# Splitting projection weights ahead of the norms, with a third pair of buffers in two layers

## The chip, the cores and the metric

The kernel runs on one core of one Trainium2 chip. The metric is the device time in microseconds (us) of one execution. In the rows, PE is TensorE (PEld its weight loads), DVE is VectorE, ACT is ScalarE, POOL is GpSimd and SP is SyncE, whose queue issues the DMAs (SPq).

## The reference, cut to what matters

The program is a stack of four layers on x, 256 tokens by 768 features. Each layer runs a graph network over 4096 edges, a token mixer (an attention of some kind) and a feed-forward or second attention part, with a layer norm ahead of each. In outline:

```python
# layer 0: x = x + mix(norm(x)) + gnn(norm(x));  x = x + experts(norm(x))      8 experts, top 2, w1 768->384, w2 384->768
# layer 1: x = x + gcn(norm(x)) + mix(...);      h = norm(x); n = norm(h)*g1 + b1
#          q, k, v = n@Wq, n@Wk, n@Wv -> attention -> routed tokens, merged; n2 = norm(m)*g2 + b2; x = x + m + ffn(n2)
# layer 2: x = x + gat(norm(x)) + mix(...);      q, k, v = norm(x)@qkv; q, k normed per head; gates from norm(x)
# layer 3: x = x + gat(norm(x)) + mix(...);      q, k, v = norm(x)@Wqkv + adapters(norm(x)) -> attention -> x
```

Where a choice of expert, head or token depends on the values, the products have to be close to full single precision.

## The kernel before, in words

All activations of a stage fit in SBUF: an arena of 21 units (one unit is 128 partitions x 1536 words, a whole 256x768 activation), seven panel buffers of 1152 KB for weights, and eight PSUM banks. A weight panel is 768 rows by 384 columns, held as 128 x 2304.

**Lanes and stages.** The work is a list of stages, each with a generator per engine, a nominal time and marks (semaphore counts) that others wait on. Segments run one after the other. A segment has one lane (start, main, main1, main2, main3) or two lanes (graph and mix), which `side_by_side` (L251) merges on each engine: the lane whose nominal clock is lowest emits next. So each engine has one fixed order, and an instruction that waits holds whatever is behind it on its engine. SP runs, per segment, the small loads in stage order and the panel loads ahead of them by a nominal 12 us; a load waits until the earlier user of its buffer has freed it.

**Split weights.** The products whose result decides a choice are made of three single-pass matmuls instead of one full-precision matmul (`three_passes`, L339): high x high, low x high, high x low, where high is the value rounded to a shorter float and low the rest. `SplitPanel` (L275) makes the two parts of a weight panel: ACT copies the whole panel into the high buffer (L289, one instruction) and POOL subtracts it from the panel into the low buffer (L295, six instructions of 384 columns). `SplitBuffers` (L299) hands out pairs of buffers in turn; a panel that takes a used pair waits until PE has finished the panel that had it. `PanelParts` (L346) is a stage of no nominal time that does this for some panels. Layer 0's experts have three pairs in turn, laid over arena units 3 to 11. Layers 1 to 3 have two pairs, over units 14 to 19.

**The norm ahead of a product.** `TileNorm` (L782) follows the drains of the product before it: for each half row DVE takes statistics, then the variance goes to POOL, which raises it to the power -0.5 (L810), and DVE normalises each of the two token tiles (L842). `KeepWarm` (L2741) is a number of bf16 matmuls with no use of their result. `TurnTiles` (L855) transposes on PE (L882), two 128x128 blocks to a bank, six banks in all: t is the token tile, j the pair of feature chunks. ACT rounds each (L898), DVE copies it (L920, or the two affine instructions of L3193 and L3239 where there is a weight and a bias) and subtracts for the low part (L909), one turn behind the copy: copy 0, copy 1, low 0, copy 2, low 1 and so on.

**Order around the change.**

- Layer 0: the graph lane ends with the alpha product (`LinearFeatures`, drained by ACT, L2860), `GateMix` and `MixRest` (DVE L1412, L1413, L1447; ACT L1462), the reload of x (`x_back`, SP L2772) and `gnn_out`; the mix lane ends with `fc2` and `added0` (L3108). Then segment main has `t0` (norm and turn), the parts of three expert panels, the router's logits (L1716), the choice of two (L1684 to L1694 on DVE) and the experts. The nominal time at which `fc2` ends is 579.3; alpha's drains stand at 572.4, 574.9 and 577.5 in the same clock, and the first sigmoid of `MixRest` (L1462) at 581.0.
- Layer 1 (main1): two norms, KeepWarm of 20, `nT` (affine), then the parts of wq, wk and wv, two panels each, then q, k and v.
- Layer 2 (main2): norm, KeepWarm of 12, turn, parts of q, the logits, parts of k, the head gates on DVE, q, the head norm of q (DVE L2603 to L2610 with a power on POOL, L715), parts of v, KeepWarm of 30, k, the head norm of k, v, then the transposes of q and k (drained at L2839) and attention.
- Layer 3 (main3): norm, KeepWarm of 8, turn, parts of wq, a fetch of adapter weights, logits, choice, KeepWarm of 24, adapters, q, k, v, attention, output.

Of the kernel before, what the change touches and what calls it, by code (L numbers as in the profile page):

```python
# [7 lines left out]
ALU = mybir.AluOpType  # L8
# [7 lines left out]
P = 128  # L16
# [838 lines left out]
class TurnTiles(Stage):  # L855
# [3 lines left out]
    def __init__(self, lane, k, x, out, normed, affine=None, parts=None, after=()):  # L859
# [3 lines left out]
        self.turns = [(t, j, lane.tile("V")) for t in range(NT) for j in range(KC // 2)]  # L863
# [8 lines left out]
        self.done = self.copied[-1]  # L872
        self.split = self.split_off[-1] if parts else None

# [14 lines left out]
    def a(self, act):  # L889
        if self.parts:  # L890
            wait_all(act, self.after)
            for (t, j, tile), mark in zip(self.turns, self.rounded):
                if self.affine:
                    act.wait_ge(*tile.drained.at)
                else:
                    act.wait_ge(*tile.filled.at)
                x = self.turned(t, j, tile)
                act.activation(self.place(self.parts[0], t, j), x, ACT.Copy).then_inc(*mark.by)  # L898
                yield self.time / len(self.turns)
# [12 lines left out]
    def v(self, dve):  # L912
        for n, (t, j, tile) in enumerate(self.turns):
            dve.wait_ge(*(self.rounded[n] if self.parts and not self.affine else tile.filled).at)
            if self.affine:
                for i in range(2):
                    c = 2 * j + i
                    ins = self.affine(dve, c, self.out[:, c, t * P:(t + 1) * P], tile.ps[:, i * P:(i + 1) * P])
            else:
                ins = dve.tensor_copy(self.place(self.out, t, j), tile.ps[:, 0:2 * P].rearrange("p (c n) -> p c n", c=2))  # L920
            ins.then_inc(*self.copied[n].by)
            if self.parts and n:
                self.low(dve, n - 1)
            yield self.time / len(self.turns)
        if self.parts:
            self.low(dve, len(self.turns) - 1)
# [1937 lines left out]
def build(nc, x_in, src, dst, edge_type, panels, cols, rows, narrow, shorts, query_t, b2, rand, head_mats,  # L2864
          a_t, bm, bb, out, last_layer=3):
    with ExitStack() as ctx:
# [22 lines left out]
        with ExitStack() as over:  # L2889
# [216 lines left out]
        M.pace = 1.0  # L3106
# [147 lines left out]
        if last_layer >= 2:  # L3254
# [103 lines left out]
            for dst_, name, at in ((3, "l2_qb", 0), (4, "l2_kb", 2), (5, "l2_vb", 4)):  # L3358
# [3 lines left out]
                if dst_ == 4:  # L3362
                    KeepWarm(S, k, 30)
# [273 lines left out]
```

## Time and profile before

| | us |
|---|---|
| median of 3 runs | 1605.93 |
| lowest and highest of them | 1605.36, 1615.04 |
| the profiled execution | 1610.71 |
| its span on the core | 1608.9 |
| PE busy | 1456.1 (91% of the span) |
| DVE busy | 877.2 (55%) |
| POOL busy | 596.3 (37%) |
| ACT busy | 462.0 (29%) |

The profile is one execution. Its page gives busy times, the chain of waits that ended last and the costliest groups of instructions; the timeline gives single instructions with the idle time before them on their engine. A matmul's duration contains pipeline time, so the distance from one matmul's start to the next is what it costs. The mean granted clock of TensorE is 0.942 of full speed.

### The profile page before, as it was taken

How to read it: one execution, taken by the hardware profiler on the slowest of the kernel's cores; microseconds unless marked ns; L12 is line 12 of the kernel's file. 1: busy time of each engine (PE TensorE's matmuls, PEld its weight loads, DVE VectorE, ACT ScalarE, POOL GpSimd, SP SyncE). 2: the span in 40 equal slices, each digit the busy share in tenths (PEclk: the TensorE clock that was granted, in tenths of full speed). 3: DMA queues.
4: the chain of work that ended last, by engine and by line, in shares of the span. 5: the costliest groups of instructions: out<-in, count | busy, mean ns of one | idle time of the engine just before them, and what ended most of it. 6: DMA issues, size and time to landing. Idle time of an engine off the chain costs nothing.

```text
span 1608.9 us, 17108 instructions
## 1 busy us (share of the span) xinstructions
PE 1456.1 (91%) x6613; PEld 1074.9 (67%) x6613; DVE 877.2 (55%) x1495; ACT 462.0 (29%) x879; POOL 596.3 (37%) x373
## 2 busy tenths in 40 slices
PE   6998987899999999989999878889998889897998
PEld 3575654576778866679976747655666757565774
DVE  5542979993029999462335651572225773556214
ACT  1002654541037765145301022400121230241113
POOL 0000977780019899079700007300003840000443
PEclk9999998799999999979999588999998999999899
DMA  5324322323344436173313034014406101421400
GB/s 184 147 107 125 98 102 59 123 114 128 131 141 155 125 116 239 56 291 127 121 75 158 1 128 156 22 59 167 177 8 267 40 0 50 189 70 41 196 1 20
DMA packets 30481, 181.73 MB, mean 113 GB/s; under 512 B 4657, under 2 KB 5169, under 8 KB 13753
## 3 DMA queue, kind: packets, MB, share of 16 engines
q1 hardware_dynamic: 30400, 180.64, 31.1%
q8 instruction: 53, 0.87, 0.2%
q14 instruction: 28, 0.22, 0.0%
HBM read 167.25 MB, written 0.79 MB: 104 GB/s over the span
## 4 chain that ended last, share of the span: by engine, by line
PE 70%; DVE 19%; issue 4%; POOL 3%; ACT 2%; DMA 2%; SPq 1%; DVEq 0%; ACTq 0%; POOLq 0%
PE bank L555 17%; PE bank L426 10%; PE bank L526 5%; DVE arena L1349 4%; PE bank L341 4%; PE bank L342 4%; PE bank L343 4%; PE bank L1266 3%; PE bank L612 3%; DVE arena L1372 2%; PE bank L3006 2%; POOL later_weight_low L295 2%; PE bank L2155 1%; PE bank L1055 1%; PE bank L1952 1%
## 5 line engine op out<-in xcount | busy, mean ns | idle before, releaser
L1331 POOL TENSOR_TENSOR arena<-arena 128x1536 f32<-128x1536 f32 (+1 forms) x96 | 323.0, 3385 | 221.4 <-ACT arena L1301 220.7
L555 PE MATMUL bank<-panel,arena 128*128 128x384 f32 x1008 | 347.2, 493 | 2.1 <-DVE arena L920 1.2
L555 PEld LDWEIGHTS bank<-panel,arena 128*128 128x128 f32 x1008 | 192.1, 193 | 121.4 <-issue 6.0
L426 PE MATMUL bank<-arena,panel 128*128 128x256 f32 x1044 | 255.0, 389 | 7.2 <-DVE arena L3239 3.1
L1301 ACT ACTIVATE arena<-bank 128x512 f32<-128x512 f32 x384 | 203.5, 601 | 138.6 <-PE bank L1266 80.2
L426 PEld LDWEIGHTS bank<-arena,panel 128*128 128x128 f32 x1044 | 202.1, 195 | 43.7 <-DVE arena L3239 3.3
L1349 DVE TENSOR_REDUCE arena<-arena 128x32 f32<-128x2048 f32 x96 | 219.5, 2286 | 4.4 <-POOL arena L1331 1.0
L810 POOL TENSOR_TENSOR small_g<-small_g,exponents 128x1 f32<-128x1 f32 x18 | 10.1, 564 | 486.9 <-DVE small_g L832 486.9
L1266 PE MATMUL bank<-gate_pairs,gate_stack 128*128 128x512 f32 x384 | 157.5, 502 | 23.3 <-ACT arena L1301 13.3
L295 POOL TENSOR_TENSOR later_weight_low<-panel,later_weight_high 128x384 fp32r<-128x384 f32 x108 | 112.2, 1077 | 64.6 <-ACT later_weight_high L289 64.6
L1266 PEld LDWEIGHTS bank<-gate_pairs,gate_stack 128*128 128x128 f32 x384 | 75.0, 199 | 61.9 <-ACT arena L1301 16.9
L2814 DVE COPY arena<-bank 128x384 f32<-128x384 f32 x52 | 28.8, 556 | 139.6 <-PE bank L555 112.3
L295 POOL TENSOR_TENSOR weight_low<-panel,weight_high 128x384 fp32r<-128x384 f32 x96 | 98.9, 1066 | 11.8 <-ACT weight_high L289 11.8
L2860 ACT ACTIVATE arena<-bank,cols 128x256 f32<-128x256 f32 x45 | 21.2, 479 | 237.4 <-PE bank L3006 187.3
L1372 DVE TENSOR_TENSOR arena<-arena,bank 128x512 f32<-128x512 f32 (+1 forms) x96 | 71.9, 749 | 32.1 <-ACT arena L1301 31.1
L526 PE MATMUL bank<-panel,arena 128*128 128x384 f32 x240 | 78.6, 488 | 4.2 <-DVE arena L2511 2.3
L526 PEld LDWEIGHTS bank<-panel,arena 128*128 128x128 f32 x240 | 45.3, 190 | 37.0 <-DVE arena L2511 3.1
L2853 DVE TENSOR_TENSOR arena<-bank,arena 128x384 f32<-128x384 f32 x44 | 24.4, 555 | 82.1 <-PE bank L526 47.4
L612 PE MATMUL bank<-panel,arena 128*128 128x384 f32 x192 | 66.8, 496 | 0.6 <-ACT arena L2860 0.6
L289 ACT ACTIVATE later_weight_high<-panel 128x2304 fp32r<-128x2304 f32 x18 | 38.0, 2128 | 99.1 <-PE bank L343 54.2
L2008 POOL TENSOR_TENSOR arena<-arena,small_m 128x512 f32<-128x512 f32 x36 | 37.3, 1039 | 53.5 <-DVE small_m L1995 34.0
L341 PE MATMUL bank<-later_input_high,later_weight_high 128*128 128x256 f32 x144 | 43.4, 301 | 13.9 <-issue 12.2
(386 smaller groups left out, 2325.2 us busy)
## 6 DMA issues: line engine op xcount, KB each, us to landing
panel<-in_panels SPq DMA_DIRECT2D x128, 1152.0 KB, 6.8
row_pair<-in_rows SPq DMA_DIRECT2D x14, 384.0 KB, 6.0
row<-in_rows SPq DMA_DIRECT2D x13, 384.0 KB, 5.6
gate_stack<-query_high SPq DMA_DIRECT2D x32, 96.0 KB, 2.2
gate_stack<-query_low SPq DMA_DIRECT2D x32, 96.0 KB, 2.1
gate_stack<-node_high SPq DMA_DIRECT2D x16, 192.0 KB, 2.7
gate_stack<-node_low SPq DMA_DIRECT2D x16, 192.0 KB, 3.2
arena<-in_x SPq DMA_DIRECT2D x2, 768.0 KB, 4.4
```

Source lines behind the costliest of these rows:

```text
L295: ins = pool.tensor_tensor(self.low[:, cut], self.load.ap[:, cut], self.high[:, cut], ALU.subtract)
L341: pe.matmul(ps, still[0], moving[0], start=start, stop=False)
L342: pe.matmul(ps, still[0], moving[1], start=False, stop=False)
L426: mm = pe.matmul(ps, w[:, c, o * P:(o + 1) * P], x[:, c, :], start=start, stop=stop)
L526: mm = pe.matmul(tiles[t].ps[:, 0:COLS], x[:, c, t * P:(t + 1) * P], w[:, c, :], start=(c == 0), stop=(c == KC - 1))
L555: mm = pe.matmul(ps, x[:, c, t * P:(t + 1) * P], w[:, c, :], start=start, stop=stop)
L612: mm = pe.matmul(tile.ps[:, 0:COLS], self.x[:, c, t * P:(t + 1) * P], w[:, c, :], start=(c == 0), stop=(c == KC - 1))
L1266: pe.matmul(tile.ps, self.stacks[b % 2][:, h, c * P:(c + 1) * P], self.pairs[:, n * 512:(n + 1) * 512], start=True, stop=True).then_inc(*t ...
L1301: act.activation(z[:, n * NB // 2:(n + 1) * NB // 2, h * LH:(h + 1) * LH], tile.ps.rearrange("p (n l) -> p n l", l=LH), ACT.Tanh, scale=0. ...
L1331: pool.tensor_tensor(z, z, q, ALU.mult).then_inc(*self.multiplied[i].by)
L1349: dve.tensor_reduce(self.out[:, c, b * NB:(b + 1) * NB], z, AX.X, ALU.add).then_inc(*self.summed[i].by)
L1372: self.lane.step("V", dve, dve.tensor_tensor(z, z, q, ALU.mult))
```

## The change

It has five parts.

1. **Layer 0.** The parts of the first two expert panels move out of main to the end of the mix lane, behind `fc2`, in the order of pairs 1, 2, 0; KeepWarm in `t0` goes from 8 to 18 matmuls.
2. **Layers 1, 2 and 3.** The first panel of q is split ahead of the norm, the second one behind the norm's stage and ahead of KeepWarm and the turn. KeepWarm goes from 20 to 26 in layer 1 and from 8 to 12 in layer 3.
3. **Third pair.** Layers 1 and 2 take three pairs in turn; the third lies over units 9 to 11. Layer 3 keeps two. The KeepWarm of 30 in layer 2 is dropped.
4. **TurnTiles.** With an affine norm, ACT does the middle pair of chunks (j = 1) in each token tile instead of DVE; this holds for layer 1's `nT` and for `n2T`.
5. **Order on DVE in TurnTiles.** All three copies of a token tile, then its three lows.

```diff
 class TurnTiles(Stage):
-        self.turns = [(t, j, lane.tile("V")) for t in range(NT) for j in range(KC // 2)]
+        self.turns = [(t, j, lane.tile(self.who(j))) for t in range(NT) for j in range(KC // 2)]
...
+        self.every = [self.copied[-2], self.copied[-1]] if affine else [self.done]
+    def who(self, j):
+        return "A" if self.affine and j == 1 else "V"
+    def copy(self, eng, t, j, tile):
...
+            if self.who(j) == "A":
+                ins = eng.activation(dst, ps, ACT.Identity, bias=b, scale=w)
+            else:
+                ins = eng.tensor_scalar(dst, ps, w, b, ALU.mult, ALU.add)
     def a(self, act):
         if self.parts:
             wait_all(act, self.after)
...
+        for n, (t, j, tile) in enumerate(self.turns):
+            if self.who(j) == "A":
+                act.wait_ge(*tile.filled.at)
+                self.copy(act, t, j, tile).then_inc(*self.copied[n].by)
+            if self.parts:
+                act.wait_ge(*(tile.drained if self.affine else tile.filled).at)
+                act.activation(self.place(self.parts[0], t, j), self.turned(t, j, tile), ACT.Copy).then_inc(
+                    *self.rounded[n].by)
     def v(self, dve):
...
+        for t in range(NT):
+            turns = [(n, j, tile) for n, (t_, j, tile) in enumerate(self.turns) if t_ == t]
+            for n, j, tile in turns:
+                if self.who(j) == "V":
+                    dve.wait_ge(*(self.rounded[n] if self.parts and not self.affine else tile.filled).at)
+                    self.copy(dve, t, j, tile).then_inc(*self.copied[n].by)
+                yield self.time / len(self.turns)
+            if self.parts:
+                for n, j, tile in turns:
+                    self.low(dve, n)
...
-            rounded("before_unit_14", 12 * UNIT)
-            later_buffers = SplitBuffers([(rounded(f"later_weight_high{i}", 6 * COLS),
-                                           rounded(f"later_weight_low{i}", 6 * COLS)) for i in range(2)])
+            rounded("before_unit_9", 7 * UNIT)
+            spare_pair = rounded("later_weight_high2", 6 * COLS), rounded("later_weight_low2", 6 * COLS)
+            rounded("before_unit_14", 2 * UNIT)
...
+            later_buffers, last_buffers = SplitBuffers(later_pairs + [spare_pair]), SplitBuffers(later_pairs)
...
         M.pace = 1.0
+        expert_buffers = SplitBuffers([weight_parts[i] for i in (1, 2, 0)])
+        first_experts = PanelParts(M, k, [PANELS["l0_w1"], PANELS["l0_w1"] + 1], expert_buffers,
+                                   after=[gates[1].done]).parts
         Idle(M, G.time() - gnn_out.time - 6.0 - M.time())
...
-        def norm_by_tiles(producer, warm, parts=None, after=(), tiles_apart=True, out=XN):
+        def norm_by_tiles(producer, warm, parts=None, after=(), tiles_apart=True, out=XN, second=None):
             n = TileNorm(S, k, X, out, 1e-5, small_g, producer=producer, tiles_apart=tiles_apart)
+            if second:
+                second()
             KeepWarm(S, k, warm)
...
-        t0 = norm_by_tiles(gnn_out, 8, input_chunks, [gnn_out.done], tiles_apart=False)
+        t0 = norm_by_tiles(gnn_out, 18, input_chunks, [gnn_out.done], tiles_apart=False)
+        first_experts = first_experts + PanelParts(S, k, [PANELS["l0_w2"]], expert_buffers, after=[gnn_out.done]).parts
...
+            qkv1 = PanelParts(S, k, [PANELS["l1_wq"]], later_buffers, after=[codes.done, codes.done_too]).parts
             hid = TileNorm(S, k, X, tok(3), 1e-5, small_g, producer=mix1)
             nrm = TileNorm(S, k, tok(3), tok(4), 1e-5, small_g, ready=hid.normed)
-            KeepWarm(S, k, 20)
+            qkv1 = qkv1 + PanelParts(S, k, [PANELS["l1_wq"] + 1], later_buffers, after=[mix1.done]).parts
+            KeepWarm(S, k, 26)
             nT = TurnTiles(S, k, tok(4), fea(5), nrm.normed,
...
             f1 = LinearFeatures(S, k, [(PANELS["l1_f1"], fea(14))], 3, act_col(k, f1T, ACT.Gelu, "l1_bf1"), "A",
-                                after=[n2T.done])
+                                after=n2T.every)
...
-            t2b = norm_by_tiles(g2, 12, later_parts, [g2.done], out=tok(3))
-            qkv2 = PanelParts(S, k, [PANELS["l2_qkv"] + i for i in range(2)], later_buffers, after=[both.done]).parts
+            qkv2 = list(PanelParts(S, k, [PANELS["l2_qkv"]], later_buffers, after=[att.done]).parts)
+            def second2():
+                qkv2.extend(PanelParts(S, k, [PANELS["l2_qkv"] + 1], later_buffers, after=[both.done]).parts)
+            t2b = norm_by_tiles(g2, 12, later_parts, [g2.done], out=tok(3), second=second2)
...
-                if dst_ == 4:
-                    KeepWarm(S, k, 30)
...
-            t3b = norm_by_tiles(mix3, 8, later_parts, [mix3.done], out=tok(4))
+            qkv3 = list(PanelParts(S, k, [PANELS["l3_wq"]], last_buffers, after=[poly.done]).parts)
+            def second3():
+                qkv3.extend(PanelParts(S, k, [PANELS["l3_wq"] + 1], last_buffers, after=[mix3.done]).parts)
+            t3b = norm_by_tiles(mix3, 12, later_parts, [mix3.done], out=tok(4), second=second3)
```

## Rows read from the trace of the kernel before

**Rows 1.** The page, chain that ended last: share of the span by engine.
```profile
PE 70%; DVE 19%; issue 4%; POOL 3%; ACT 2%; DMA 2%; SPq 1%; DVEq 0%; ACTq 0%; POOLq 0%
```

**Rows 2.** Timeline, end of layer 0's lanes: start, us, engine, line, count, [idle <-releaser].
```profile
669.83 1.21 ACT L2860 ACTIVATE arena<-bank,cols 128x256 f32<-128x256 f32 x3
673.53 1.75 DVE L3108 TENSOR_TENSOR arena<-arena 128x1536 f32<-128x1536 f32 x1
...
675.66 0.42 DVE L1412 TENSOR_TENSOR arena<-arena 128x256 f32<-128x256 f32 x1
...
677.13 0.42 DVE L1447 TENSOR_TENSOR arena<-bank,arena 128x256 f32<-128x256 f32 x1 [0.59 <-PE bank L426]
...
678.71 0.42 DVE L1413 TENSOR_TENSOR arena<-arena 128x256 f32<-128x256 f32 x1
...
682.82 0.55 POOL L810 TENSOR_TENSOR small_g<-small_g,exponents 128x1 f32<-128x1 f32 x1 [38.43 <-DVE small_g L832]
```

**Rows 3.** Timeline, layer 0 from the normalised tile to the first expert.
```profile
687.86 6.14 ACT L289 ACTIVATE weight_high<-panel 128x2304 fp32r<-128x2304 f32 x3
...
689.44 5.29 PE L1716 MATMUL bank<-narrow,arena 128*128 128x8 f32 x24 [1.90 <-DVE arena L920]
...
690.12 26.81 POOL L295 TENSOR_TENSOR weight_low<-panel,weight_high 128x384 fp32r<-128x384 f32 x27 [4.89 <-ACT weight_high L289]
...
696.00 0.55 PE L341 MATMUL bank<-input_high,weight_high 128*128 128x256 f32 x1 [1.27 <-DVE arena L1725]
```

**Rows 4.** Single lines of DVE, whole run: ns min/median/max, first and last start.
```profile
L1343 DVE TENSOR_TENSOR query_low<-arena,query_high x6: 881/3410/4170, 190.3 to 592.0; 128x768 fp32r<-128x768 f32 x6
L1687 DVE TENSOR_TENSOR arena<-arena,rank x6: 175/548/946, 697.9 to 1499.8; 128x16 f32<-128x16 f32 x4, 128x20 f32<-128x20 f32 x2
```

**Rows 5.** Timeline, DVE in layer 2's head norms.
```profile
1258.61 2.50 DVE L2605 TENSOR_TENSOR arena<-arena,small_g 128x1536 f32<-128x1536 f32 x1
...
1273.31 1.95 DVE L2843 TENSOR_TENSOR arena<-bank,row_pair 128x384 f32<-128x384 f32 x4
```

**Rows 6.** Timeline, layer 1 from the last normalised tile to q.
```profile
956.07 1.37 DVE L3193 TENSOR_SCALAR arena<-bank,cols 128x128 f32<-128x128 f32 x4
...
961.81 0.42 DVE L909 TENSOR_TENSOR later_input_low<-arena,later_input_high 128x256 fp32r<-128x256 f32 x1 [0.15 <-ACT later_input_high L898]
963.96 11.52 POOL L295 TENSOR_TENSOR later_weight_low<-panel,later_weight_high 128x384 fp32r<-128x384 f32 x12 [8.64 <-ACT later_weight_high L289]
...
969.82 0.55 PE L341 MATMUL bank<-later_input_high,later_weight_high 128*128 128x256 f32 x1 [12.19 <-issue]
```

**Rows 7.** Waits of PE, 963 to 1017: us in total, times, longest.
```profile
PE bank L341 <- POOL later_weight_low L295: 3.4, 2, 1.7
```

**Rows 8.** Timeline, the second affine turn of layer 1.
```profile
1078.13 3.92 DVE L3239 TENSOR_SCALAR arena<-bank,cols 128x128 f32<-128x128 f32 x12
...
1082.10 2.50 PE L426 MATMUL bank<-arena,panel 128*128 128x256 f32 x5 [3.08 <-DVE arena L3239]
```

**Rows 9.** Timeline, layer 2: POOL's queue, the fillers, the turned q and k.
```profile
1240.12 0.66 PE L341 MATMUL bank<-later_weight_high,later_input_high 128*128 128x384 f32 x1 [1.52 <-issue]
...
1255.09 6.65 PE L2755 MATMUL bank<-iota,ident 128*128 128x512 bf16 x30
1257.55 8.86 POOL L295 TENSOR_TENSOR later_weight_low<-panel,later_weight_high 128x384 fp32r<-128x384 f32 x6 [0.39 <-ACT later_weight_high L289]
1266.52 4.17 POOL L715 TENSOR_TENSOR small_g<-small_g,exponents 128x24 f32<-128x24 f32 x1
1270.65 16.15 POOL L295 TENSOR_TENSOR later_weight_low<-panel,later_weight_high 128x384 fp32r<-128x384 f32 x12
...
1294.63 5.51 DVE L2839 TENSOR_SCALAR arena<-bank,cols 128x256 f32<-128x256 f32 x12
```

**Rows 10.** Windows: span, us, PE, PEld, DVE, ACT, POOL busy (count), PEclk, DMA, GB/s.
```profile
970.00:975.50 5.50, 5.50 (x26) 5.50 (x27) 0.48 (x1) 0.00 (x0) 5.48 (x6) 0.50 0.77 286
```

**Rows 11.** Timeline, layer 3: the fillers ahead of the adapters.
```profile
1492.86 7.81 PE L2755 MATMUL bank<-iota,ident 128*128 128x512 bf16 x24
```

More of the change, by code:

```diff
@@ L872, in __init__ @@
         self.done = self.copied[-1]
+        self.every = [self.copied[-2], self.copied[-1]] if affine else [self.done]
         self.split = self.split_off[-1] if parts else None
+    def who(self, j):
+        return "A" if self.affine and j == 1 else "V"
+    def copy(self, eng, t, j, tile):
+        if not self.affine:
+            return eng.tensor_copy(self.place(self.out, t, j), self.turned(t, j, tile))
+        weight, bias = self.affine
+        for i in range(2):
+            c = 2 * j + i
+            dst, ps = self.out[:, c, t * P:(t + 1) * P], tile.ps[:, i * P:(i + 1) * P]
+            w, b = self.k.col(weight, c), self.k.col(bias, c)
+            if self.who(j) == "A":
+                ins = eng.activation(dst, ps, ACT.Identity, bias=b, scale=w)
+            else:
+                ins = eng.tensor_scalar(dst, ps, w, b, ALU.mult, ALU.add)
+        return ins
     def t(self, pe):
@@ L891, in a @@
             wait_all(act, self.after)
[L892 to L899, printed above, removed]
+        for n, (t, j, tile) in enumerate(self.turns):
[7 more added lines that the diff above has]
+            yield self.time / len(self.turns)
     def turned(self, t, j, tile):
@@ L912, in v @@
     def v(self, dve):
[L913 to L926, printed above, removed]
+        for t in range(NT):
[4 more added lines that the diff above has]
+                    self.copy(dve, t, j, tile).then_inc(*self.copied[n].by)
+                yield self.time / len(self.turns)
+            if self.parts:
+                for n, j, tile in turns:
+                    self.low(dve, n)
 class Graph(Stage):
@@ L2892, in build @@
             later_low = rounded("later_input_low", UNIT)
[L2893 to L2895 removed]
+            rounded("before_unit_9", 7 * UNIT)
+            spare_pair = rounded("later_weight_high2", 6 * COLS), rounded("later_weight_low2", 6 * COLS)
+            rounded("before_unit_14", 2 * UNIT)
+            later_pairs = [(rounded(f"later_weight_high{i}", 6 * COLS), rounded(f"later_weight_low{i}", 6 * COLS))
+                           for i in range(2)]
+            later_buffers, last_buffers = SplitBuffers(later_pairs + [spare_pair]), SplitBuffers(later_pairs)
             later_high = rounded("later_input_high", UNIT)
@@ L3487, in build @@
             qkv3 = qkv3 + PanelParts(S, k, [PANELS[name] + i for name in ("l3_wk", "l3_wv") for i in range(2)],
-                                     later_buffers).parts
+                                     last_buffers).parts
             q3 = LinearFeatures(S, k, [(PANELS["l3_wq"], later_parts)], KC, plus_col_scaled(k, fea(3), "l3_bqk", DH ** -0.5), "V",
```

12 lines of the change are left out of this document (2 added, 10 removed).

## The prediction

> **What bounds the kernel now.** I read the chain of waits first: 70% of it is TensorE, 19% VectorE, 3% GpSimd [rows 1]. So an edit is worth what it takes out of TensorE's idle stretches, or out of the VectorE and GpSimd work that fills them. The timeline then shows five such places. In layer 0 the last mixes on VectorE (six instructions of L1412 and L1413, first and last shown) release the output transposes [rows 2], and the first expert matmul comes 1.27 us after the logits end [rows 3]. In layer 1 TensorE is idle for 12.19 us, until the low part of wq is there [rows 6], and waits twice more for low parts, 3.4 us together [rows 7]. `n2T` ends on twelve affine instructions of VectorE [rows 8]. In layer 2 GpSimd's queue is full from 1257.55 to 1290.9: a split, the power of q's head norm, two splits, the power of k's [rows 9]. In layer 3 fillers run up to the adapters [rows 11].
>
> **Unit prices.** The high part of a panel costs ScalarE 6.14 / 3 = 2.05 us, the low part GpSimd 26.81 / 27 = 0.99 us an instruction, six of them 5.9 us [rows 3]. A layer's first q group of 54 three-pass matmuls has 0.213 us from start to start at the lower of TensorE's two clocks (1.2 GHz, granted 0.50) in 970.0 to 975.5: 5.50 us for 26 [rows 10].
>
> What a split costs VectorE beside it: L2605, 128x1536 with two SBUF inputs, took 2.50 us beside splits [rows 5], L3108 of the same shape 1.75 us with GpSimd idle [rows 2], so 0.75 us more. L1687, a tiny one, took 0.175 alone and up to 0.946 beside them [rows 4]. L1343 has a minimum of 0.88 and a median of 3.41 us [rows 4], in a stretch where GpSimd's instructions are long. That is a wait for the GpSimd instruction in flight: half of one, 0.5 us, for a lone VectorE instruction, nearly all, 0.9 us, for one right behind another. But L2843, which reads PSUM and one SBUF input, took 1.95 / 4 = 0.49 us beside splits [rows 5]: nothing extra. For instructions that the change newly puts beside a split, the price is bounded by 0 (as L2843) and 0.95 (as L1687); I take 0.5 and 0.9 by what stands in front. The Trainium skill (GPSIMD Engine Reference, section 8, Key points) says that GpSimd shares its SBUF interfaces with VectorE, and that instructions with two SBUF inputs or in a two-port mode contend. By that rule the sums below hold with the sign that they have; without it they would be those of the first rival. The rows here agree, 2.50 against 1.75 us and 0.49 us.
>
> **Layer 0: +3.4 us.** In ScalarE's order the two high parts come behind alpha's last drain (nominal 577.5) and ahead of the first sigmoid (581.0), since `fc2` ends at 579.3. So they start at 671.0 [rows 2] and end at 675.2; the first sigmoid, due at 673.6, runs at 675.2, which its mix at 675.66 hides. The panels' loads go out as `fc2` frees its buffers, at some 651 and 660, and `x_back`, which SP issued at 640.3, now comes behind them; it has until 673.5, and I cost it at nothing (if it came late, each us is a us). GpSimd subtracts from 673.1, twelve instructions. Beside them on VectorE stand L3108 and the six mixes [rows 2]: 0.6 + 0.5 + 0.9, less the 0.59 us that VectorE waited at 677.13 anyway, then 0.5 + 3 x 0.9: together 4.6 us. GpSimd, held up in turn (0.3 for each mix, 1.7 for L3108), ends at 673.1 + 12 x 0.96 + 3.5 = 688.1; the power of the norm, which ran at 682.82, is queued behind it, against 687.5 by VectorE's delay alone: 0.6 more. So the normalised tiles come 5.0 us late. Against that: the last copy is one low earlier on VectorE, -0.33, and the 1.27 us between logits and experts go, since both parts are long ready: 5.0 - 0.3 - 1.3 = +3.4. Ten more fillers (2.2 us at 6.65 / 30 [rows 9]) run while TensorE waits for the norm. Ends: -1.6 with no contention, +6 with every wait at 0.95. The splits' lead of two panels is worth nothing later: TensorE has no idle time in the steady loop over experts.
>
> **Layer 1: -8.5 us.** wq's first low part is made at 934 to 940, beside an output product that TensorE bounds: hidden. The second one starts behind the norm's last power at 955.3 and runs to 962. The turn begins as before at 956.07, or half a us later by contention with the last normalise. VectorE's affine work falls from 12 instructions to 8 (0.33 us each, [rows 6]), but its six lows have two SBUF inputs: three of them beside the split, 3 x 0.9. Copies and lows: 956.6 + 1.3, lows to 961.8, copies to 963.1, then ScalarE's rounding and the last low: 964.7, where it was 962.2 [rows 6]. TensorE starts at 964.7 and not at 969.82: -5.1 (ends: -7.5 at 962.3 without contention, -3.8). It starts at the lower clock as before, since it is idle for 7 us first. Then wk's first part takes the free third pair at 964.2, long before it is due at 980; wk's second and both of wv are due 4 us or more after they are ready. So the 3.4 us of [rows 7] go.
>
> **n2T: -1.3 us.** Four of twelve instructions of 0.33 us go to ScalarE, which is idle [rows 8]. Ends -1.5 and -0.8, if ScalarE ends last.
>
> **Layer 2: -1.5 us.** q's first part is made at 1212 to 1220 under the graph's product, the second at 1230 to 1236 beside the turn, whose instructions read PSUM: hidden, but for 0.5 us on the last normalise. Logits 0.3 us earlier by the order of copies; then q's product follows at once, and the 1.52 us ahead of it go [rows 9]: it ends at 1253.7 instead of 1255.0. Beside k's splits (1243 to 1255, since their third pair is free) now stands the choice of heads, 22 small instructions, which ran mostly free. At a total of 0.6 us each they end near 1255.5, with the four drains at 1257.5: q's head norm starts 1.6 us later than at 1255.9. It then runs free of splits, 7.5 us instead of 10.5, and asks for its power at 1265.0, not 1266.5. Behind it on GpSimd stand both splits of wv, 16.15 us [rows 9], as before: the third pair can't bring them forward past that power. So L2839 starts at 1293.1 instead of 1294.63: -1.5. TensorE, without its 6.65 us of fillers, is idle for 10 us before wv and starts it at the lower clock, some 2.5 us lost, which ends at 1291.7, just inside. Ends: -4.4 (head gates not delayed) and +2.5 (all 16 of them that contend at 0.95, and v late).
>
> **Layer 3: -0.2 us.** The choice of experts runs free of splits and ends 3.8 us earlier, but the fillers end at 1500.67 [rows 11] and bound it. ScalarE's second high part holds the rounding up by 0.7 us, and the new order on VectorE gives back as much. Ends -3 and +1.
>
> **The sum.** 3.4 - 8.5 - 1.3 - 1.5 - 0.2 = -8.1 us. The profiled execution took 1610.7 us (span 1608.9), 4.8 above the median of 1605.9; the sum is a difference, so it comes off the median: 1597.8, I say 1598. With the ends that are likely together (a -5 to +5 us around the sum), 1593 to 1603 is this case's own range.
>
> **The rivals.**
>
> - *The splits cost VectorE nothing in these places* (0.20). For: PSUM-reading work isn't slowed, and GpSimd may lose the race for each turn. Against: 2.50 against 1.75 us. Then layer 0 is -1.6 - 0.3, layer 1 -7.5 - 3.4, n2T -1.3, layer 2 -4.4, layer 3 -0.2: -18.7, 1587.
> - *TensorE's clock stays high* (0.08). The longer fillers bridge the norms, and the first products of layers 0 and 1 run at 2.4 GHz: at 0.119 instead of 0.213 us, 27 and 15 matmuls, -4, and the 24 logits some -2.5: 1591. Against: in both layers 2 us or more of idle time remain behind them.
> - *The norm's power waits behind the subtractions in layer 0* (0.10), the slower side. If every subtraction there stretches to 8.86 / 6 = 1.48 us [rows 9], GpSimd ends at 673.1 + 17.8 = 690.9, and power, tiles and experts come 7.9 us late or, with the statistics of VectorE contending too (12 x 0.5), 14; less 1.6 that is +12. Layer 1 in the same way -5, layer 2 +2.5, n2T -1.3: +8, 1614. It decides where layers 0 and 2 together lose more than the 9.8 us that layer 1 and n2T give.
> - *The third pair does nothing* (0.07): the parts are ready and TensorE waits for something else, so the 3.4 us of layer 1 stay: 1601.
>
> The forecast has 0.55. The range 1587 to 1606 reaches to the first rival's time and to the forecast's upper ends together. About 1%, 16 us, is what a measurement can tell from no change. Faster than 1590: most of the first rival and a third of the second, 0.18; slower than 1622: 0.03; within: 0.79.
>
> **What would show it.** In the profile after: L1412 and L1413 near 1 us each with GpSimd busy from 673, and L810 after 686 (layer 0); the first q matmul of layer 1 some 7 us after the turn begins, and no wait of L341 for a low part; L2605 at 1.75 us; wv's twelve subtractions still behind L715. Wrong would be: mixes at 0.42 us beside splits, or a TensorE that waits in layer 1 until 968 for q.

## The result

The changed kernel takes 1606.3 us (median of 20 runs, 1604.7 to 1608.4). The kernel before, timed beside it 20 times, takes 1609.1 (1605.0 to 1615.0). The ratio is 0.9979, 95% interval 0.9969 to 0.9988: 3 us less, a difference that can be measured, but 0.2% and not the 0.5% that was forecast. Two things came apart. The base, 1605.9, was a median of three executions and lay 3.2 us under that of twenty: two of the three are among the eight fastest of the twenty, and that was chance. And the sum of -8.1 us became -2.8.

The profiled execution has a span of 1606.0 us (1608.9 before) at a granted clock of 0.939. The page's chain of waits (shares of the span) differs from [rows 1] by a point or two, GpSimd's share above all, so it doesn't tell what happened:

```profile
PE 71%; DVE 19%; issue 4%; ACT 2%; DMA 2%; POOL 1%; SPq 1%; DVEq 0%; ACTq 0%; POOLq 0%
```

What can is the same instruction looked up in both traces. Most source lines behind 880 are 15 to 25 higher in the changed kernel: L3129 is L3108 of before, L1427 and L1428 are L1412 and L1413, L1462 on VectorE is L1447, L1731 is L1716, L1967 is L1952, L928 is L909. The copy L920 is now L881, and the affine instructions of L3193 are L890 (VectorE) and L888 (ScalarE). This execution was already 0.53 us late where nothing had changed yet (L3129 at 674.06, its twin at 673.53 [rows 2]), and that is taken off layer 0 below.

**Layer 0** in the timeline of VectorE and GpSimd (start, us, engine, line):

```profile
674.06 2.28 DVE L3129 TENSOR_TENSOR arena<-arena 128x1536 f32<-128x1536 f32 x1
676.37 0.42 DVE L1462 TENSOR_TENSOR arena<-bank,arena 128x256 f32<-128x256 f32 x1
676.71 0.76 DVE L1427 TENSOR_TENSOR arena<-arena 128x256 f32<-128x256 f32 x1
677.51 1.11 DVE L1428 TENSOR_TENSOR arena<-arena 128x256 f32<-128x256 f32 x1
...
682.05 1.10 DVE L1428 TENSOR_TENSOR arena<-arena 128x256 f32<-128x256 f32 x1
```
```profile
673.72 14.11 POOL L295 TENSOR_TENSOR weight_low<-panel,weight_high 128x384 fp32r<-128x384 f32 x12 [28.81 <-ACT weight_high L289]
687.79 1.30 POOL L810 TENSOR_TENSOR small_g<-small_g,exponents 128x1 f32<-128x1 f32 x2
```

Each mix takes 0.76 to 1.21 us where [rows 2] has 0.42, while L1462, which reads PSUM, keeps its 0.42. The first power of the norm waits for the twelfth subtraction (its input was ready at 686.75), and the second runs behind the first. On TensorE:

```profile
693.25 5.29 PE L1731 MATMUL bank<-narrow,arena 128*128 128x8 f32 x24 [2.52 <-DVE arena L881]
698.40 0.56 PE L341 MATMUL bank<-input_high,weight_high 128*128 128x256 f32 x1
```

The logits start 3.81 us later than in [rows 3], the first expert matmul follows them at once and is 2.40 us later: +1.9 net.

**Layer 1, the turn and q:**

```profile
960.19 1.36 DVE L890 TENSOR_SCALAR arena<-bank,cols 128x128 f32<-128x128 f32 x4
...
966.78 0.76 DVE L928 TENSOR_TENSOR later_input_low<-arena,later_input_high 128x256 fp32r<-128x256 f32 x2 [0.66 <-ACT later_input_high L916]
...
967.59 0.58 PE L341 MATMUL bank<-later_input_high,later_weight_high 128*128 128x256 f32 x1 [6.51 <-DVE later_input_low L928]
```

TensorE now waits for the turned input and not for the weights, 6.51 us where [rows 6] has 12.19. The kernel came into this layer 3.46 us late, and q starts 2.23 us early: -5.7. The waits of [rows 7] for low parts are gone, 3.4 us. The first matmuls behind q, k and v, and the next eight of the same line, stand in the changed kernel and in the one before at

```profile
1009.34 2.00 PE L1967 MATMUL bank<-arena 64*128 64x256 f32 x16 [0.81 <-DVE arena L2858]
1014.62 2.08 PE L1967 MATMUL bank<-arena 64*128 64x256 f32 x8
```
```profile
1016.09 2.00 PE L1952 MATMUL bank<-arena 64*128 64x256 f32 x16 [0.81 <-DVE arena L2843]
1020.99 1.13 PE L1952 MATMUL bank<-arena 64*128 64x256 f32 x8
```

So behind v the kernel stands 6.75 us ahead: -10.2 for the layer. The second pair of rows shows what comes next: the granted clock is at its lower level (1.2 GHz) from 1014 to 1017 in the changed kernel alone (its mean from 1010 to 1020 is 0.83, and 1.00 over the same work before), and the same eight matmuls take 2.08 us for 1.13. Behind that stretch the lead is 5.17.

**n2T, layers 2 and 3:**

```profile
1072.95 2.64 DVE L890 TENSOR_SCALAR arena<-bank,cols 128x128 f32<-128x128 f32 x8
...
1075.69 0.77 PE L426 MATMUL bank<-arena,panel 128*128 128x256 f32 x1 [1.85 <-issue]
...
1259.31 4.16 POOL L715 TENSOR_TENSOR small_g<-small_g,exponents 128x24 f32<-128x24 f32 x1 [8.70 <-DVE small_g L2623]
1263.44 16.12 POOL L295 TENSOR_TENSOR later_weight_low<-panel,later_weight_high 128x384 fp32r<-128x384 f32 x12
...
1270.81 0.66 PE L341 MATMUL bank<-later_weight_high,later_input_high 128*128 128x384 f32 x1 [9.66 <-issue]
...
1458.62 18.57 PE L526 MATMUL bank<-panel,arena 128*128 128x384 f32 x48 [2.31 <-DVE arena L2526]
...
1496.54 2.92 PE L2650 MATMUL bank<-row_pair,arena 128*128 128x128 f32 x24 [1.26 <-issue]
...
1500.70 0.37 PE L341 MATMUL bank<-later_input_high,later_weight_high 128*128 128x256 f32 x1
```

L426 is 6.41 us ahead of [rows 8], where the kernel was 4.96 ahead at the fillers of that norm: -1.45. L715 and v's twelve subtractions behind it are 7.2 us ahead of [rows 9], where the kernel came in 6.3 ahead: -0.9. In layer 3 the adapters (L2650) now wait 1.26 us. Their weights are asked for at 1480.92, behind four panels, and the matmuls start 15.6 us later; before it was 16.3 us, with no wait. In both traces a load in that place takes about 16 us to land. The first q matmul is 4.5 us ahead, where the end of the mixing product was 3.9 ahead: -0.6.

These five add up to 1.9 - 10.2 - 1.45 - 0.9 - 0.6 = -11.25 us. But the span is only 2.9 shorter: 8.4 us went in between, in code that the change doesn't touch. The largest piece, 3.0, is at the row of L526 above, the third mixing product. Before, it was

```profile
1465.52 15.75 PE L526 MATMUL bank<-panel,arena 128*128 128x384 f32 x48 [2.31 <-DVE arena L2511]
```

Then its matmuls started 0.32 us apart; here the first eight start 0.64 us apart. The granted clock is at its lower level from 1454 to 1464; before, it was from 1460 to 1464, over the last polynomial output and the idle time ahead of the product. Two more pieces are of the same kind, 1.6 us at the stretch of 1014 to 1017 and 1.6 at one of 1567 to 1570, neither of which the trace of before has. These three are 6.2 of the 8.4 us. The rest is small: 0.5 at the start, 1.1 from 698 to 932, and 0.6 in three pieces between 1017 and 1448. Other low stretches cancel: the one at 717 to 724 lies over the matmuls that 713 to 720 had before, 881 to 884 costs what 812 to 815 did, and 1099 to 1103 costs 1.7 us where before lost 1.6 more at 1081 to 1088. The product lost 2.8 us for 5.7 us of low clock inside it, which is half. The Trainium skill (TensorE: Matmul & The Clock Gate, section Terms) puts the price of low clock at its time by the share that isn't granted, half of it here; the trace agrees.

### The profile page after: what moved, and what is told of

Same layout as the page of the kernel before. It is cut to its first block, busy times and chain, and to the rows that moved or that the text cites. A ratio compares the mean times of both kernels' runs of the same rounds, so it can differ in the third digit from the quotient of the medians.

```text
span 1606.0 us, 17079 instructions
## 1 busy us (share of the span) xinstructions
PE 1460.0 (91%) x6590; PEld 1080.1 (67%) x6603; DVE 875.5 (55%) x1487; ACT 464.7 (29%) x887; POOL 595.4 (37%) x373
## 4 chain that ended last, share of the span: by engine, by line
PE 71%; DVE 19%; issue 4%; ACT 2%; DMA 2%; POOL 1%; SPq 1%; DVEq 0%; ACTq 0%; POOLq 0%
PE bank L555 17%; PE bank L426 10%; PE bank L526 5%; DVE arena L1364 4%; PE bank L341 4%; PE bank L342 4%; PE bank L343 4%; PE bank L1281 3%; PE bank L612 3%; DVE arena L1387 2%; PE bank L3024 2%; PE bank L2170 1%; PE bank L1070 1%; PE bank L1967 1%; PE bank L1988 1%
## 5 line engine op out<-in xcount | busy, mean ns | idle before, releaser
L426 PE MATMUL bank<-arena,panel 128*128 128x256 f32 x1044 | 252.5, 386 | 6.0 <-DMA panel<-in_panels 2.4
L426 PEld LDWEIGHTS bank<-arena,panel 128*128 128x128 f32 x1044 | 200.4, 194 | 41.6 <-issue 3.4
L526 PE MATMUL bank<-panel,arena 128*128 128x384 f32 x240 | 81.4, 501 | 4.2 <-DVE arena L2526 2.3
L526 PEld LDWEIGHTS bank<-panel,arena 128*128 128x128 f32 x240 | 46.6, 196 | 38.5 <-DVE arena L2526 3.1
L2034 ACT ACTIVATE arena<-bank,small_m 128x256 f32<-128x256 f32 x72 | 33.3, 469 | 95.6 <-DVE small_m L2005 83.1
## 6 DMA issues: line engine op xcount, KB each, us to landing
row_pair<-in_rows SPq DMA_DIRECT2D x14, 384.0 KB, 10.3
```

Source lines behind the costliest of these rows:

```text
L426: mm = pe.matmul(ps, w[:, c, o * P:(o + 1) * P], x[:, c, :], start=start, stop=stop)
L526: mm = pe.matmul(tiles[t].ps[:, 0:COLS], x[:, c, t * P:(t + 1) * P], w[:, c, :], start=(c == 0), stop=(c == KC - 1))
```

## The experiments

The runs came in four sets, each on one chip beside the kernel before, so across sets the ratios compare better than the medians. after_again, no_l0 and warm_mix3 are one set. "Clock part" is (1 - granted clock) x span, so half of the time at the lower level: what this would cost if TensorE were always busy. "Rest" is the time less that. It is an index: low clock in idle time costs nothing, and the granted clock is recorded to 0.001, which is 1.6 us of span. All are medians; the kernel before had 1610.4 to 1611.1 in the later sets.

| kernel | us (lowest to highest) | ratio to before, 95% | clock part | rest |
|---|---|---|---|---|
| before, 18 runs | 1609.6 (1605.2 to 1614.9) | | 90.0 | 1519.2 |
| changed (after_again) | 1606.6 (1602.6 to 1608.7) | 0.9978, 0.9965 to 0.9990 | 97.9 | 1508.3 |
| no_l0 | 1591.1 (1585.7 to 1594.8) | 0.9886, 0.9865 to 0.9906 | 86.6 | 1504.8 |
| no_l0_again | 1593.2 (1588.0 to 1597.0) | 0.9898, 0.9881 to 0.9916 | 90.7 | 1503.2 |
| warm_mix3 | 1602.9 (1601.7 to 1604.9) | 0.9960, 0.9945 to 0.9976 | 92.9 | 1510.0 |
| no_l0_delay | 1598.8 (1596.9 to 1603.3) | 0.9929, 0.9910 to 0.9948 | 95.1 | 1504.8 |
| no_l0_delay1 | 1593.2 (1590.5 to 1598.2) | 0.9894, 0.9872 to 0.9916 | 84.3 | 1509.4 |
| after_delay | 1600.1 (1594.8 to 1605.3) | 0.9935, 0.9914 to 0.9956 | 89.5 | 1510.1 |
| before_delay | 1613.1 (1610.9 to 1615.5) | 1.0017, 1.0006 to 1.0029 | 95.1 | 1519.1 |
| only_l0 | 1615.3 (1613.7 to 1618.0) | 1.0029, 1.0017 to 1.0040 | 95.2 | 1520.8 |
| two_pairs | 1602.5 (1599.3 to 1605.4) | 0.9947, 0.9929 to 0.9966 | 90.5 | 1512.2 |
| no_l0_kw30 | 1593.9 (1591.7 to 1595.9) | 0.9894, 0.9873 to 0.9915 | 84.4 | 1509.8 |
| no_l0_kw18 | 1595.5 (1588.8 to 1601.9) | 0.9899, 0.9872 to 0.9926 | 87.7 | 1506.9 |
| l0_one | 1603.0 (1598.2 to 1604.0) | 0.9945, 0.9926 to 0.9964 | 94.5 | 1507.6 |
| no_l0_l3 | 1592.8 (1585.7 to 1597.3) | 0.9886, 0.9860 to 0.9911 | 86.7 | 1506.7 |
| no_l0_warm | 1592.8 (1590.1 to 1593.7) | 0.9889, 0.9872 to 0.9906 | 85.9 | 1506.1 |

### Do the low stretches repeat?

Edit: none, both kernels again.

> The kernel before, unchanged, for a second trace of it. Theory A (the clock's low stretches follow from the order and spacing of the work, and repeat): the same low stretches within 3.5 us, among them one of 3 us at 1460 and none that covers the third mixing product (L526 at 1465 to 1481), whose matmuls start 0.31 us apart at full clock and 0.64 at half. Theory B (they fall by chance in each execution): short low stretches move or come and go, and the span differs from 1608.9 by 2 us or more with the same order of work.

> The changed kernel, unchanged, for a second trace and time. Theory A: again a low stretch of 10 us from about 1454 to 1464 over the first eight matmuls of the third mixing product, which costs 3.3 us against the kernel before; ratio 0.998. Theory B: that stretch is 3 to 4 us or gone in this execution, the product takes 15.7 us and not 18.6, and the other places of low clock differ as well.

These traces behaved nearly as theory A says. The changed kernel's second trace has its low stretches within 1 us of the first, 1455 to 1465 among them; before has again 1458 to 1462, ahead of the product, and lacks only the stretch at 17 to 23. That is not the whole of it, though. The times of single executions spread by 6 to 10 us, and those of the kernel before fall into groups: near 1605.5 us the granted clock is 0.946 or 0.947, above 1613 it is 0.939 to 0.942. So the code alone does not fix the stretches. The Trainium skill (TensorE: Matmul & The Clock Gate, Part 1) says that one kernel can meet the gate at another phase in each execution. The spread and the stretch at 17 to 23 agree, and so do two traces of the next section.

### Layer 0's part undone

```diff
-        expert_buffers = SplitBuffers([weight_parts[i] for i in (1, 2, 0)])
-        first_experts = PanelParts(M, k, [PANELS["l0_w1"], PANELS["l0_w1"] + 1], expert_buffers,
-                                   after=[gates[1].done]).parts
...
-        t0 = norm_by_tiles(gnn_out, 18, input_chunks, [gnn_out.done], tiles_apart=False)
-        first_experts = first_experts + PanelParts(S, k, [PANELS["l0_w2"]], expert_buffers, after=[gnn_out.done]).parts
+        t0 = norm_by_tiles(gnn_out, 8, input_chunks, [gnn_out.done], tiles_apart=False)
+        expert_buffers = SplitBuffers(weight_parts)
+        first_experts = PanelParts(S, k, [PANELS["l0_w1"], PANELS["l0_w1"] + 1, PANELS["l0_w2"]], expert_buffers,
+                                   after=[gnn_out.done]).parts
```

> The changed kernel with the first layer's part alone undone (both panels split behind the norm, eight fillers). Theory 1 (the early split costs what the trace shows): 1.9 to 3.4 us less than the changed kernel, 1603 to 1604.5 on the scale of 1606.3; mixes at 0.42 us, first expert matmul with about 1.3 us of idle time ahead of it. Theory 2 (the clock decides): the shift of 2 to 3 us moves the low stretches behind it, so the difference to the changed kernel is anything from -6 to +3 us and its place is not layer 0. Theory 3 (the early split pays): slower than the changed kernel by 1 us or more.

> The changed kernel without its first-layer part, unchanged, for a second trace: the first one was the fastest of its six executions (1585.7, 162 us of low clock; the slowest 1594.8, 178 to 182). If its executions share one pattern of low stretches up to 890 and part behind it by chance: a median of 1590 to 1593 again, and a trace that has no low stretch at 713 to 724, 1075 to 1103 or 1341 to 1379, whatever its time. If the first trace was a stroke of luck that the others don't share, some of these are there.

15.5 and 13 us less than the changed kernel, far beyond what the delay in its trace (+1.9, or 3.3 at the logits) can give; theory 1 falls as it stood. Theory 2 has the place right and the size wrong: it allowed 6 us. The difference is spread over the whole kernel, and 2 us or more of it lie ahead of any change: the traces of no_l0 are 2.1 and 2.6 us ahead of the changed kernel's at 600 us, where all three run the same code. Windows of TensorE in the changed kernel (stretch, us, busy, count, granted clock, DMA share, GB/s):

```profile
700.00:740.00 40.00, 39.45 (x245) 0.88 0.33 119
1060.00:1130.00 70.00, 64.39 (x221) 0.95 0.32 116
1340.00:1400.00 60.00, 53.36 (x236) 0.91 0.36 131
1440.00:1480.00 40.00, 34.87 (x168) 0.87 0.03 6
```

and in the second trace of no_l0:

```profile
700.00:740.00 40.00, 39.45 (x276) 1.00 0.49 178
1060.00:1130.00 70.00, 63.97 (x228) 1.00 0.41 155
1340.00:1400.00 60.00, 53.69 (x229) 1.00 0.39 145
```

From 700 to 740 both run the same expert matmuls with TensorE always busy, and one does 276 of them, the other 245. Its low stretches at 717, 1075, 1099, 1341 and 1372 are missing. The first trace has none of them either, but both were the fastest executions of their sets. A third look at the same code is in the trace of no_l0_warm (below), whose edit acts only in layer 3, behind 1400. It took 1593.5 us:

```profile
700.00:740.00 40.00, 39.45 (x256) 0.91 0.44 160
1060.00:1130.00 70.00, 64.37 (x230) 1.00 0.42 158
1340.00:1400.00 60.00, 55.37 (x244) 1.00 0.35 132
```

So the stretch in the first window (713 to 720 here) comes and goes between executions of one code, and the kernel before has it too. The other four are missing in all three traces. Why they come with layer 0's part is open.

### The delay alone

```diff
-        added0 = Vector(M, lambda dve, step: dve.tensor_tensor(X, X, tok(e_), ALU.add), after=[fc2.done, x_back])
+        def add0(dve, step):
+            step(dve.tensor_tensor(X, X, tok(e_), ALU.add))
+            step(dve.tensor_scalar(X, X, 1.0, None, ALU.mult))
+            step(dve.tensor_scalar(X, X, 1.0, None, ALU.mult))
+            return dve.tensor_scalar(X, X, 1.0, None, ALU.mult)
+
+        added0 = Vector(M, add0, after=[fc2.done, x_back])
```

This was put into no_l0 (and with one pass instead of three), into the changed kernel and into the kernel before.

> The changed kernel without its first-layer part (1591 in the last set, the changed one 1606), plus a pure delay where the early split stood: three more passes of VectorE over X at about 0.95 us each, behind one another ahead of the last mixes, so the norm comes 2.3 to 2.8 us later and nothing else changes. Theory 1 (the early split itself costs the 15 us, somewhere that the trace hides): 1593 to 1594. Theory 2 (the split's cost is the delay of 2 to 4 us, and the rest is low clock, which falls on other work once everything behind layer 0 is shifted): clearly more than the delay, 1597 to 1607, with about 190 us of low clock (0.94) where the kernel without the delay had 162 to 182 (0.943 to 0.949).

> As the kernel with the pure delay in layer 0, with one extra pass of VectorE over X (0.95 us, of which 0.59 fall into a wait) in place of three. The kernel without delay took 1591.1, with three passes 1598.8. If a delay costs its length: 1591.5 to 1592. If the cost comes from the low stretches of the clock that a shift brings on or leaves out, it need not lie between the two in proportion: 1593 to 1599 where the seven low us at 717 and those behind them are already there, near 1591 where they are not; the sum of the low stretches says which.

> The kernel before, with three extra passes of VectorE over X (0.95 us each) ahead of the last mixes and nothing of the change: a delay of 2.3 to 2.8 us in layer 0. If a shift there costs more than its length in any kernel, as in the changed one without its first-layer part (+7.7): 1614 to 1618. If the kernel before already has the low stretches that a shift brings on (713 to 720 and 1376 to 1383 are in its traces): its length, 1612 to 1613.

> The changed kernel with the same three passes. They stand beside the early subtractions, whose contention then meets fewer of the mixes, so the net delay is between 1 and 2.8 us. If a delay costs its length: 1607 to 1609. If low stretches come and go with the shift: outside that, 1600 to 1604 where those over busy work (717, 1075, 1099, 1454) move off it, up to 1613 where more come.

No split is early in no_l0_delay. Its three passes take 0.96 us each, and the first expert matmul comes 1.8 us later than in no_l0 (all such delays are net of how far apart the two traces are at 600 us). What they cost is 7.7 us by the medians of two sets, 6.9 by the ratios against no_l0 and 5.0 against no_l0_again, whose interval overlaps (0.9881 to 0.9916 against 0.9910 to 0.9948). So it is likely more than its length, as theory 2 has it, and not certain. Its low stretches are the changed kernel's, 716 to 723, 1074 to 1078, 1098 to 1102 and 1340 to 1344 among them:

```profile
700.00:740.00 40.00, 39.45 (x248) 0.89 0.46 166
1060.00:1130.00 70.00, 64.49 (x222) 0.95 0.33 121
1340.00:1400.00 60.00, 55.51 (x256) 0.97 0.35 132
```

With one pass nothing can be measured (0.9894, between the ratios of no_l0 and no_l0_again). The kernel before pays 2.4, the delay's length: it has the stretch at 713 with and without. The clearest is after_delay. Beside the early subtractions each added pass takes longer, and they delay the first expert matmul by 5.0 us, where 1 to 2.8 were expected:

```profile
674.26 1.64 DVE L3131 TENSOR_SCALAR arena<-arena 128x1536 f32<-128x1536 f32 x1
```

And yet the kernel is 7 us faster than the changed one by its ratio, 6.5 by the medians, and the intervals lie apart (its trace is of its fastest execution, 1594.8).

```profile
700.00:740.00 40.00, 39.45 (x244) 0.86 0.30 105
1060.00:1130.00 70.00, 64.37 (x230) 1.00 0.34 129
1340.00:1400.00 60.00, 55.73 (x252) 0.97 0.35 132
```

Its stretches at 1075 and 1099 are gone, and each matmul there that took 0.63 and 0.85 us takes 0.38 and 0.49. No reading in which work takes the time that it takes explains a gain from a delay. What is not shown is which moment decides; that was not tried.

### Layer 0's part alone, and half of it

only_l0 is the kernel before with layer 0's part put in, the lines that no_l0 takes out. l0_one is the changed kernel with one early panel:

```diff
-        first_experts = PanelParts(M, k, [PANELS["l0_w1"], PANELS["l0_w1"] + 1], expert_buffers,
+        first_experts = PanelParts(M, k, [PANELS["l0_w1"]], expert_buffers,
...
-        first_experts = first_experts + PanelParts(S, k, [PANELS["l0_w2"]], expert_buffers, after=[gnn_out.done]).parts
+        first_experts = first_experts + PanelParts(S, k, [PANELS["l0_w1"] + 1, PANELS["l0_w2"]], expert_buffers, after=[gnn_out.done]).parts
```

> The kernel before with the first layer's part alone (both panels split ahead of fc2's end, 18 fillers). By the forecast's step +3.4 us: 1613. By the trace of the changed kernel (+1.9 net at the first expert matmul) 1611.5. If the clock's low stretches move as they did in the changed kernel: up to 1620. If the early split pays: below 1609.

> The changed kernel with only one of the two expert panels split early. By the trace, six subtractions (5.9 us from 673.7) stand beside the X pass and three of the mixes, so VectorE's delay is 2.3 us in place of 4.0, the norm's power waits for nothing on GpSimd, and the 1.3 us ahead of the first expert matmul still go: first expert matmul 1.7 us earlier than in the changed kernel, near the place it has without the early split. By time at equal clock 1.7 us below the changed kernel, 1604.5; if the shift matters as much as in the kernels with the pure delay, anywhere between 1591 and 1605; if the contention were not what delays, same as changed, 1606.

only_l0 is 4.7 us slower by its ratio, and its interval, 2.7 to 6.4 us, holds the +3.4 of the step; of its medians the rest is up 1.6 us and the clock part 1.9 (93.3 for the kernel before in that set). With one panel, the trace has the power of the norm at once behind VectorE and the last mix at 0.43 us, since GpSimd is done; the first expert matmul comes 0.7 us earlier than in the changed kernel, net of the start, and not 1.7. 3.6 us are measured by the medians and 5.3 by the ratios, again more than the place gives.

### The third pair, the fillers, layer 3

two_pairs is the changed kernel with `SplitBuffers(later_pairs)` in place of the three; no_l0_kw30 is no_l0 with `KeepWarm(S, k, 30)` back ahead of wv; no_l0_kw18 has 18 fillers in layer 0; no_l0_l3 has layer 3's part undone too.

> The changed kernel with two pairs of buffers in layers 1 and 2 in place of three, the same instructions in the same order. By the forecast's step the two waits for low parts in layer 1 come back: 3 to 3.5 us more in the trace there (two idle times of 1.7 us ahead of a matmul group, released by a subtraction of GpSimd), and k's splits in layer 2 start when q's product ends, some 3 us later. Time 1609 to 1610 if the clock stays as it is. Rival: with q's product 2 us earlier the parts are late in other places: no idle time comes back and the time stays at 1606.

> The changed kernel without its first-layer part and with the 30 fillers ahead of wv in layer 2 back. Theory 1 (the fillers keep the clock up over wv's product and the attention behind it, both of which stood in low stretches of 10 us at 1250 to 1260 and 1278 to 1288 in the trace without them): 3 to 6 us less, 1585 to 1588. Theory 2 (as forecast: what the low clock costs in wv's product ends inside the wait for VectorE): same within 1 us, 1590 to 1592, or 0.5 us more if the fillers end after the split.

> The changed kernel without its early split in layer 0, but with its 18 fillers ahead of the turn in place of 8. Forecast's view: they run while TensorE waits for the norm, cost nothing and gain nothing, 1591. If they hold the clock up over the turn, the 24 logits (5.29 us at half clock) and the first expert group: 2 to 4 us less, 1587 to 1589, and no low stretch from 684 to 697. If they only move the stretch, as in the changed kernel (683 to 686, then 693 to 703): 1591 to 1599 with the pattern of the delayed kernel.

> The changed kernel without the parts of layer 0 and of layer 3 (both panels of wq split behind the third mixing product, eight fillers). By the forecast's step +0.2 us: 1591. By the changed kernel's trace (the choice of experts ends 2.8 us earlier against the mixing product's end, of which 1.4 are lost again waiting for a row): 1592.4. All work up to 1435 is the same, so the low stretches are the same up to there, and this one shows what the part of layer 3 is worth without them.

With two pairs the waits of [rows 7] come back to the tenth (waits of TensorE, 960 to 1060):

```profile
PE bank L341 <- POOL later_weight_low L295: 3.4, 2, 1.7
```

Net of the start, its trace is 4.2 us behind the changed kernel's at the end of v. Then it gets 1.6 back at once, since its clock is not low at 1014. The rest is 3.9 us up, the clock part 7.4 down, and the kernel 4.1 us faster (5.0 by the ratios, whose intervals just touch), where 1609 to 1610 was expected at an unchanged clock. So the third pair is worth its 3.4 us where it acts, and a low clock elsewhere took them back. The other three are no_l0 within their intervals: the 30 fillers were not needed, 18 in place of 8 hold no clock (it is low from 688 to 698), and layer 3's part is worth nothing measurable.

### Fillers where the clock fell

Ten fillers (in the changed kernel, then in no_l0) ahead of the last polynomial output, eight ahead of the third mixing product:

```diff
+                if h == H and self.warm:
+                    for _ in range(self.warm):
+                        pe.matmul(out.ps[:, 0:512], self.k.ident.bitcast(BF16)[:, 0:P], self.k.iota.bitcast(BF16),
+                                  start=True, stop=True)
                 pe.wait_ge(*self.raised[h - 1].at)
...
+            KeepWarm(M, k, 8)
             mix3 = LinearTokens(M, k, [(PANELS["l3_proj"], fea(18))], 2, onto(X), after=[poly.done],
```

> The changed kernel with ten fillers in TensorE's idle time ahead of the last polynomial output and eight ahead of the third mixing product. Theory A (the low clock over that product is where the gain went): the product takes 15.7 us and not 18.6, the end comes 2.5 to 3.3 us earlier, 1603 to 1603.8 on the scale of 1606.3. Rival: the clock falls all the same, or has fallen before the fillers; they then run at half clock and the product starts up to 1 us later: same to 1 us slower.

> The same, with ten fillers ahead of the last polynomial output and eight ahead of the third mixing product. In the changed kernel they took 3.7 us off, because a low stretch of 10 us lay over that product; here 3.4 us of one do. If the fillers are worth what they keep at full clock: 1 to 1.7 us less than without, 1589.5. If the stretch only moves to the next idle time: 1591. A version that beats both kernels, either way.

In the changed kernel, 3.7 us less:

```profile
1456.39 1.90 PE L2775 MATMUL bank<-iota,ident 128*128 128x512 bf16 x8
1458.78 15.75 PE L526 MATMUL bank<-panel,arena 128*128 128x384 f32 x48 [0.49 <-DVE arena L2531]
```

The product is back at 15.75 us, so here the low clock was the cause of its 2.8 us. In no_l0, where only a short stretch lies there, the fillers give nothing. The version that beats both kernels is no_l0: 0.9886 and 0.9898 of the kernel before.

## Why the prediction was wrong

The forecast was 1598 us in 1587 to 1606; 1606.3 is just outside, and the change gives a third of what was forecast. By its steps:

- **Layer 0, +3.4:** measured +1.9 in the trace, +4.7 alone. The mechanism held: the six mixes took 3.6 us more, L3129 0.5 more, the power waited for the subtractions (end at 687.8 for 688.1), the 1.27 us ahead of the experts went. The waits inside the mixes were 0.34 to 0.79 us each where 0.5 and 0.9 had been put, so the logits came 3.3 us late and not 4.7. The Trainium skill's rule on two-SBUF-input instructions (GPSIMD Engine Reference, section 8) held in its direction.
- **Layer 1, -8.5:** measured -10.2. Taken from where the affine work would have begun (956.07 [rows 6] and the 3.46 us), q started 8.1 us later where 8.6 were forecast, and 3.4 us of waits went. Some 1.1 us more went in short pieces inside the three products.
- **n2T, -1.3:** -1.45. **Layer 2, -1.5:** -0.9. v's splits stand behind L715 as said, and the 9.66 us of idle time ahead of wv did no harm.
- **Layer 3, -0.2:** -0.6. The cap was not the fillers but the adapters' load behind four panels.
- **The sum** is the step that failed: "the sum is a difference, so it comes off the median", as if all work between the parts kept its time. The parts gave 11.25 us, more than the 8.1 forecast, and the work between them lost 8.4, of which 6.2 in three stretches of low clock. The medians say the same: the clock part is 7.9 us up against the kernel before, the rest 10.9 down. I had a clock term, but for one place and for one sign ("TensorE's clock stays high", 0.08). None was there for stretches that move onto other work. What decides where they fall stays open.
- **The base** was the other: 1605.9 is 3.2 us low, by chance. From 1609.1 the forecast would have been 1601, and a range moved with it would have held 1606.3, with the same error in its sum.

Rivals: splits do cost VectorE, and neither the slower side nor the idle third pair came.

## What to carry to other kernels

When TensorE's clock is low for a tenth of the span in some twenty stretches, a shift of 2 to 5 us can re-deal them: here a delay seems to have cost 5 to 7 us in one kernel, took 7 off another, and cost no more than its length in a third. So give the sum a clock term of both signs, and widen the range by it. Judge a part by the offset of the same instruction between two traces, ahead of it and behind it, and by the time less its clock part, before believing the total: here a useful edit (the third pair) looked like a loss and a harmful delay like a gain. And look at what stands on VectorE beside work that moves early on GpSimd: here the instructions that read PSUM kept their time, and those with two SBUF inputs lost some.

## What the runs showed of the hardware

- VectorE beside GpSimd's subtractions: 128x256 with two SBUF inputs 0.76 to 1.21 us (0.42 alone), 128x1536 2.28 (1.75 alone), with a PSUM input 0.42 (no change). With one SBUF input it depends on the operation: 128x1536 times a constant took 1.64 in after_delay and 0.96 alone in no_l0_delay, while a sum over 128x1536 (L2618 of the changed kernel) took 1.75 both beside subtractions, at 1268.07, and alone, at 1251.68. GpSimd was slowed less: 14.11 us for twelve, 1.18 each, where 0.99 is its own.
- One and the same code, but for 2.8 us of VectorE work, had 162 us at the lower clock in one trace and 198 in the other (no_l0 and no_l0_delay, spans 1583.9 and 1597.9).
- The adapters' load, 384 KB asked for behind four panels, took 16 us; the page's median for the other loads of this buffer is 10.3 (6.0 before).
